# The attention matrix build taken chunk by chunk, with its bias row accumulated inside it, on one Trainium2 chip

## The chip, the cores and the metric

The kernel runs on all 8 cores of one Trainium2 chip. The 16 batch elements are shared out, two to a core; each core works through its two sequences of 4096 tokens one after the other, and the cores don't exchange data. The time is device microseconds of the slowest core. Lower is better.

## What is computed

The reference, cut to what matters here (D = 1024, 16 heads of 64, bias terms kept):

```
x = x + 0.5 * ffn(layernorm(x))          # 1024 -> 64 -> per-channel MLP -> 1024
y = layernorm(x)
q = y @ Wq + bq ;  k = y @ Wk + bk
pooled_q = softmax-weighted sum of q over the sequence, per head
pooled_k = softmax-weighted sum of k * pooled_q, per head
x = x + (pooled_k * q) @ Wt + bt + q
x = x + 0.5 * ffn(layernorm(x))
```

The two pooled vectors are one per sequence, so the attention's output for a whole sequence is a product with one matrix: y @ M + row, with M = Wq @ (diag(p) Wt + I), where p holds pooled_k (itself a product with pooled_q) for the 1024 channels, and row the same built from the biases.

## The kernel before, in words

Each sequence is taken in three phases. Phase A goes over 8 tiles of 512 tokens: first feed-forward, statistics, scores. Phase B works on the whole sequence: softmax, pooling, the key side, and then the **build** of M. Phase C goes over the 8 tiles again and multiplies the tokens by M, adds, does the second feed-forward and writes the output. Each engine's program is written out by hand in its own order; semaphores (`S["name"]`, counted up by the producer, `wait_ge` at the consumer) tie them together.

The build, at the end of phase B:

- VectorE scales the 8 chunks of 128 rows of Wt (held in `r1_s`, 1024 columns) by `p_s[:, 2, c]` (line 906, semaphore `v_Tm`), writes 66 further columns of each chunk (line 909, `v_T`; they give M's products with the feed-forward input and the moments), and then, after all eight, adds the identity block to each chunk (line 914, `v_T`). In the profile `r1_s` and `r2_s` both read `r_s`, since they share a buffer.
- TensorE waits for all 16 counts of `v_T`. It then makes M in 24 groups u = 3c + g: c is the block of 128 rows of M, g the column group (512, 512 and 66 columns, `cgrp(g)`). A group is 8 matmuls over the chunks j into bank `pb[u % 4]` (line 513, `p_m`), with the centred Wq in `r2_s` as the weights.
- ScalarE copies the even groups to `m_s` (line 1116, `s_me`), VectorE the odd ones (line 920, `v_me`). From u = 4 on TensorE waits for the copy of group u - 4 before it writes the bank.
- When all 24 are copied, TensorE makes `mg_s` in 3 column groups, each in bank `pb[g]`: rows 0 to 64 are the 65-row product of the first feed-forward's output matrix with M (line 522, 8 matmuls), row 96 the bias row (line 525, 8 matmuls with a one-column weight from `colb_s`, and line 527, one matmul that adds `wx_s` row 96). VectorE copies the 65 rows (line 925, `v_mg`), ScalarE the one row (line 1121, `s_mg`). TensorE waits for both before phase C.
- Phase C's `products` (lines 535 to 556) write banks 0 to 3 and, for 66 columns, bank 4 or 5; after the 8 matmuls over `m_s` (line 548) comes the one over `mg_s` (line 555).

`r2_s` is loaded by SyncE's queue from a centred copy in DRAM (`wqc_d`), `r1_s` by GpSimd's (`wt_l`), both ahead of the build. GpSimd's queue waits for `v_mg` and `s_mg` before it loads the next sequence's Wq over `r1_s`; the loads of the next sequence's tokens follow, each after `v_x3` of its tile. In phase C the output goes through `ob_s`, which lies over `r2_s`.

## Time and profile before

| | |
|---|---|
| Median of 3 runs | 1010.5 us (1009.74 to 1011.83) |
| The profiled execution, its own time | 1008.25 us |
| Its span, slowest core (core 7) | 1006.7 us |
| Spans of the eight cores | 1002.8 to 1006.7 us |
| TensorE busy on that core | 735.5 us, 73% |
| VectorE busy | 558.6 us, 55% |
| ScalarE busy | 340.0 us, 34% |

The profiled execution is one run, and its time is 1.55 us more than the span of its slowest core. Times inside it count from the span's start on the core named. In the rows PE is TensorE's matmuls, PEld its weight loads, DVE VectorE, ACT ScalarE, POOL GpSimd and SP SyncE. Matmuls overlap, so one's recorded duration is longer than the distance between two starts; the distance is what counts in a stream. PEclk is the granted clock of TensorE: 0.50 is 1.2 GHz and 1.00 is 2.4 GHz.

### The profile page before, as it was taken

Reading aid. Unit: us, or ns where it says so; the run is one execution under the profiler, and the core shown is the slowest. Engines: PE = TensorE matmul, PEld = TensorE weight load, DVE = VectorE, ACT = ScalarE, POOL = GpSimd, SP = SyncE. Lnnn points to the kernel's source line nnn. Section 1 sums busy time; section 2 is a strip of 40 time slices with the busy share of each in tenths; the row PEclk is TensorE's granted clock in tenths of the full one; section 3 lists DMA queues with packets and bytes.
Section 4 is the critical chain, followed back from the end, with each engine's and each line's share of the span. In section 5 each row is a group of like instructions: output and inputs, shape, how many; then the busy total and the mean of one; then the engine's idle time right before and its main releaser. Section 6 shows DMA issues by size and latency. Waiting matters only on the chain.

```text
span 1006.7 us, 16412 instructions; the slowest of 8 cores (1002.8 to 1006.7 us)
## 1 busy us (share of the span) xinstructions
PE 735.5 (73%) x5198; PEld 361.9 (36%) x5198; DVE 558.6 (55%) x1531; ACT 340.0 (34%) x675; POOL 29.3 (3%) x41
## 2 busy tenths in 40 slices
PE   0367777645459999999985778655449999999995
PEld 0154534213324444444432333213324444444441
DVE  3527577742242256666665687763242246666666
ACT  0458687430001122222223788550001123222221
POOL 1000000000000000000000100000000000000000
PEclk9977776655569999999995555556568999999996
DMA  5999780004300414888899990000700001222224
GB/s 166 173 181 169 124 141 1 1 1 79 90 1 1 64 22 106 172 172 167 173 181 213 160 165 2 1 0 15 154 1 1 1 2 63 98 91 85 85 84 167
DMA packets 37447, 89.88 MB, mean 89 GB/s; under 512 B 3506, under 2 KB 11954, under 8 KB 36724
## 3 DMA queue, kind: packets, MB, share of 16 engines
q0 software_dynamic: 25632, 44.34, 30.8%
q1 hardware_dynamic: 11732, 44.50, 11.9%
q8 instruction: 45, 0.74, 0.3%
q14 instruction: 38, 0.31, 0.1%
HBM read 97.51 MB, written 35.65 MB: 132 GB/s over the span
## 4 chain that ended last, share of the span: by engine, by line
PE 59%; DVE 17%; issue 10%; ACT 8%; DMA 3%; DVEq 1%; POOLq 1%; ACTq 0%; POOL 0%; SPq 0%
PE pb L548 22%; PE pb L335 8%; PE pb L513 6%; DVE xN_s L782 6%; ACT junk_s L1040 5%; PE pb L564 3%; PE pb L555 3%; PE pb L403 3%; DVE hbuf_s L691 2%; PE pb L433 2%; DMA wxt_s<-woutT_l 2%; PE pb L551 2%; PE pb L491 1%; PE pb L458 1%; DVE r_s L989 1%
## 5 line engine op out<-in xcount | busy, mean ns | idle before, releaser
L1040 ACT ACTIVATE junk_s<-xN_s 128x1024 bf16<-128x1024 bf16 x192 | 202.9, 1057 | 256.0 <-DVE xN_s L935 218.9
L548 PE MATMUL pb<-m_s,xT_s 128*128 128x512 bf16 x1024 | 257.7, 380 | 1.2 <-DVE mg_s L925 1.2
L935 DVE SCALAR_TENSOR_TENSOR xN_s<-pb,stat_r,xN_s 128x512 bf16<-128x512 f32 x128 | 96.0, 750 | 134.8 <-PE pb L555 134.8
L335 PE MATMUL pb<-hbuf_s,w2d_s 128*128 128x256 bf16 x512 | 118.0, 315 | 34.8 <-DVE hbuf_s L691 34.7
L691 DVE TENSOR_SCALAR hbuf_s<-sT_s,inner_s,nb_s 128x256 bf16<-128x256 bf16 x512 | 136.5, 346 | 8.4 <-ACT sT_s L1055 8.4
L548 PEld LDWEIGHTS pb<-m_s,xT_s 128*128 128x128 bf16 x1024 | 95.8, 97 | 121.0 <-issue 13.3
L551 PE MATMUL pb<-m_s,xT_s 128*128 128x66 bf16 x512 | 99.0, 193 | 0.0
L782 DVE TENSOR_TENSOR xN_s<-pb,xN_s 128x512 bf16<-128x512 f32 x128 | 83.4, 687 | 13.8 <-PE pb L403 10.5
L335 PEld LDWEIGHTS pb<-hbuf_s,w2d_s 128*128 128x128 bf16 x512 | 50.0, 100 | 104.8 <-issue 93.6
L403 PE MATMUL pb<-wx_s,gte_s 65*128 65x512 bf16 x128 | 66.5, 543 | 25.8 <-DVE xN_s L782 24.8
L989 DVE TENSOR_TENSOR r_s<-pb,xN_s 128x512 f32<-128x512 f32 x128 | 81.5, 680 | 6.6 <-PE pb L564 5.1
L513 PE MATMUL pb<-r_s 128*128 128x512 bf16 (+1 forms) x384 | 64.4, 331 | 14.0 <-DVE r_s L914 14.0
L551 PEld LDWEIGHTS pb<-m_s,xT_s 128*128 128x128 bf16 x512 | 49.4, 96 | 7.9 <-issue 0.3
L555 PE MATMUL pb<-mg_s,gte_s 97*128 97x512 bf16 x128 | 48.7, 380 | 0.0
L513 PEld LDWEIGHTS pb<-r_s 128*128 128x128 bf16 x384 | 29.8, 100 | 48.5 <-issue 20.8
L1116 ACT ACTIVATE m_s<-pb 128x512 bf16<-128x512 f32 (+1 forms) x24 | 11.4, 473 | 104.1 <-PE pb L513 104.1
L564 PE MATMUL pb<-wx_s,go_s 64*128 64x512 bf16 x128 | 42.8, 424 | 3.2 <-ACT go_s L1062 2.6
L920 DVE CAST m_s<-pb 128x512 bf16<-128x512 f32 (+1 forms) x24 | 12.9, 536 | 52.9 <-PE pb L513 52.9
L379 PE MATMUL pb<-wa_s,xT_s 128*128 128x82 bf16 x512 | 35.5, 260 | 9.1 <-DVE st_s L769 4.2
L403 PEld LDWEIGHTS pb<-wx_s,gte_s 65*128 65x128 bf16 x128 | 13.2, 105 | 72.5 <-issue 71.5
L1110 ACT ACTIVATE xs_s<-xs_s 128x512 f32<-128x512 f32 x4 | 2.5, 636 | 103.7 <-DVE xs_s L821 103.7
L379 PEld LDWEIGHTS pb<-wa_s,xT_s 128*128 128x128 bf16 x512 | 32.9, 137 | 12.9 <-issue 12.9
(179 smaller groups left out, 667.2 us busy)
## 6 DMA issues: line engine op xcount, KB each, us to landing
out<-r_s SPq DMA_DIRECT2D x64, 512.0 KB, 3.3
xN_s<-xN POOLq DMA_DIRECT2D x16, 1024.0 KB, 23.6
xT_s<-xT POOLq DMA_DIRECT2D x8, 1024.0 KB, 16.6
r_s<-wqT_l SPq DMA_DIRECT2D x1, 4096.0 KB, 16.6
r_s<-wkT_l POOLq DMA_DIRECT2D x2, 2048.0 KB, 29.4
r_s<-wq_l POOLq DMA_DIRECT2D x2, 2048.0 KB, 16.6
m_s<-wk_l POOLq DMA_DIRECT2D x2, 2048.0 KB, 15.9
r_s<-wt_l POOLq DMA_DIRECT2D x2, 2048.0 KB, 24.3
```

What stands on the lines that cost most here:

```text
L335: e.matmul(pb[7][:, 0:256], w2d_s[:, h, :], h_s[:, (FI * f + h) % NHS, :], start=(h == 0), stop=(h == FI - 1)).then_inc(S["p_dg"], 1)
L403: e.matmul(pb[u % 2][:], gte_s[0:65, blk(4 * t + u // 2)], wx_s[0:65, half(u % 2)], start=True, stop=True).then_inc(S["p_x1"], 1)
L513: mm = e.matmul(pb[u % 4][:, 0:cs.stop - cs.start], r2_s[:, j, blk(c)], r1_s[:, j, cs], start=(j == 0), stop=(j == NCH - 1))
L548: e.matmul(out[:], xT_s[:, k, c, blk(b)], m_s[:, c, half(v)], start=(c == 0), stop=False)
L551: e.matmul(ext, xT_s[:, k, c, blk(b)], m_s[:, c, D:ME], start=(c == 0), stop=False)
L555: e.matmul(out[:], gte_s[:, blk(4 * k + b)], mg_s[:, half(v)], start=False, stop=True).then_inc(S["p_mm"], 1)
L564: e.matmul(pb[2 * (i % 2) + v][:], go_s[:, blk(b)], wx_s[0:64, half(v)], start=True, stop=True).then_inc(S["p_o"], 1)
L691: e.tensor_scalar(out=h_s[:, n % NHS, :], in0=sT_s[:, f % 2, :], scalar1=inner_s[:, 0, h:h + 1], scalar2=nb1_s[:, h:h + 1], op0=ALU.mult, ...
L782: e.tensor_tensor(out=xN_s[:, b, half(u % 2)], in0=pb[u % 2][:], in1=xN_s[:, b, half(u % 2)], op=ALU.add).then_inc(S["v_x1"], 1)
L935: e.scalar_tensor_tensor(out=xN_s[:, nb, half(v)], in0=pb[pair + v][:], scalar=stats["r1"][:, nb:nb + 1], in1=xN_s[:, nb, half(v)], op0=AL ...
L989: e.tensor_tensor(out=ob_s[:, slot, half(v)], in0=pb[pair + v][:], in1=xN_s[:, nb, half(v)], op=ALU.add).then_inc(S["v_x3"], 1)
L1040: e.activation(out=junk_s[:], in_=xN_s[:, nb, :], func=AF.Square, bias=0.0, scale=1.0, accum_out=stats[key][:, nb:nb + 1]).then_inc(S["s_s ...
```

## The change

Three things, once per sequence:

1. VectorE adds the identity block of chunk c - 1 right after it has scaled chunk c, and before the 66 further columns of chunk c. `v_T` so reaches 2(j + 1) when chunk j is complete.
2. TensorE takes the first four groups (u = 0 to 3, banks 0 to 3) side by side: for each chunk j it waits for `v_T` of that chunk alone and issues one matmul for each of the four. The 8 matmuls per column group of the bias row follow within the same loop, into row 96 of banks 4, 5 and 6, after a first matmul each with `oneb_s` and `wx_s`; a new semaphore `p_row` tells that they are done. Groups 4 to 23 are as before. ScalarE copies the three bias rows after its copy of u = 2.
3. The 65-row product goes to banks 5, 6 and 7. TensorE's wait for `s_mg` stands ahead of it, and its wait for `v_mg` has moved into phase C, behind the first 8 matmuls of the first block.

```diff
--- before.py
+++ after.py
@@ -150,7 +150,7 @@
              "v_pm", "p_tp", "v_mx", "v_mc", "v_nb", "v_nd", "p_bc", "v_sub", "s_exp", "v_dn",
              "v_er", "p_dn", "v_rd", "p_pool", "v_px", "v_ms", "v_nm", "v_pxc", "p_pxt", "v_pxt",
              "p_pw", "v_mk", "p_sel", "v_pa", "v_p", "v_wka", "p_wk", "v_ck", "p_wgk", "v_wgk",
-             "p_ks", "v_Tm", "v_T", "p_m", "s_me", "v_me", "p_mg", "v_mg", "s_mg",
+             "p_ks", "v_Tm", "v_T", "p_m", "s_me", "v_me", "p_row", "p_mg", "v_mg", "s_mg",
              "p_mm", "v_x2", "v_ext", "v_t2", "v_q2", "v_var2", "s_ln2", "s_r2", "v_sw", "p_o",
              "v_x3", "d_ob0", "d_ob1", "d_ob2", "d_ob3"]
     for t in range(NT):
@@ -497,37 +497,45 @@
             spread(3 * si + 2)
             project(si, 1)
 
-            e.wait_ge(S["v_T"], 2 * NCH * (si + 1))
             e.wait_ge(S["ld_wqc"], 16 * (si + 1))
             e.wait_ge(S["v_p"], 2 * si + 2)
-            for c in range(NCH):
+            for g in range(3):
+                cs = cgrp(g)
+                e.matmul(pb[4 + g][96:97, 0:cs.stop - cs.start], oneb_s[96:97, 0:1],
+                         wx_s[96:97, cs], start=True, stop=False)
+
+            for j in range(NCH):
+                e.wait_ge(S["v_T"], 2 * NCH * si + 2 * (j + 1))
+                for u in range(4):
+                    c, cs = u // 3, cgrp(u % 3)
+                    mm = e.matmul(pb[u][:, 0:cs.stop - cs.start], r2_s[:, j, blk(c)],
+                                  r1_s[:, j, cs], start=(j == 0), stop=(j == NCH - 1))
+                    if j == NCH - 1:
+                        mm.then_inc(S["p_m"], 1)
                 for g in range(3):
-                    u = 3 * c + g
-                    if u >= 4:
-                        if u % 2 == 0:
-                            e.wait_ge(S["s_me"], 12 * si + u // 2 - 1)
-                        else:
-                            e.wait_ge(S["v_me"], 12 * si + u // 2 - 1)
                     cs = cgrp(g)
-                    for j in range(NCH):
-                        mm = e.matmul(pb[u % 4][:, 0:cs.stop - cs.start], r2_s[:, j, blk(c)],
-                                      r1_s[:, j, cs], start=(j == 0), stop=(j == NCH - 1))
-                    mm.then_inc(S["p_m"], 1)
+                    mm = e.matmul(pb[4 + g][96:97, 0:cs.stop - cs.start], colb_s[:, 0, j:j + 1],
+                                  r1_s[:, j, cs], start=False, stop=(j == NCH - 1))
+            mm.then_inc(S["p_row"], 1)
+            for u in range(4, 3 * NCH):
+                c, cs = u // 3, cgrp(u % 3)
+                if u % 2 == 0:
+                    e.wait_ge(S["s_me"], 12 * si + u // 2 - 1)
+                else:
+                    e.wait_ge(S["v_me"], 12 * si + u // 2 - 1)
+                for j in range(NCH):
+                    mm = e.matmul(pb[u % 4][:, 0:cs.stop - cs.start], r2_s[:, j, blk(c)],
+                                  r1_s[:, j, cs], start=(j == 0), stop=(j == NCH - 1))
+                mm.then_inc(S["p_m"], 1)
             e.wait_ge(S["s_me"], 12 * (si + 1))
             e.wait_ge(S["v_me"], 12 * (si + 1))
+            e.wait_ge(S["s_mg"], 3 * (si + 1))
             for g in range(3):
                 cs = cgrp(g)
-                nw = cs.stop - cs.start
                 for c in range(NCH):
-                    e.matmul(pb[g][0:65, 0:nw], wxt_s[:, c, :], m_s[:, c, cs],
-                             start=(c == 0), stop=(c == NCH - 1))
-                for c in range(NCH):
-                    e.matmul(pb[g][96:97, 0:nw], colb_s[:, 0, c:c + 1], r1_s[:, c, cs],
-                             start=(c == 0), stop=False)
-                e.matmul(pb[g][96:97, 0:nw], oneb_s[96:97, 0:1], wx_s[96:97, cs],
-                         start=False, stop=True).then_inc(S["p_mg"], 1)
-            e.wait_ge(S["v_mg"], 3 * (si + 1))
-            e.wait_ge(S["s_mg"], 3 * (si + 1))
+                    mm = e.matmul(pb[5 + g][0:65, 0:cs.stop - cs.start], wxt_s[:, c, :],
+                                  m_s[:, c, cs], start=(c == 0), stop=(c == NCH - 1))
+                mm.then_inc(S["p_mg"], 1)
 
         def bank_free(si, i, v):
             if i >= 2:
@@ -550,6 +558,8 @@
                     if v == 1:
                         e.matmul(ext, xT_s[:, k, c, blk(b)], m_s[:, c, D:ME],
                                  start=(c == 0), stop=False)
+                if k == 0 and b == 0:
+                    e.wait_ge(S["v_mg"], 3 * (si + 1))
                 if v == 1:
                     e.matmul(ext, gte_s[:, blk(4 * k + b)], mg_s[:, D:ME], start=False, stop=True)
                 e.matmul(out[:], gte_s[:, blk(4 * k + b)], mg_s[:, half(v)],
@@ -902,17 +912,19 @@
             e.tensor_mul(p_s[:, 2, :], p_s[:, 1, :], p_s[:, 0, :]).then_inc(S["v_p"], 1)
             e.wait_ge(S["v_p"], 2 * si + 2)
             e.wait_ge(S["ld_wt"], 16 * (si + 1))
-            for c in range(NCH):
-                e.tensor_scalar(out=r1_s[:, c, 0:D], in0=r1_s[:, c, 0:D],
-                                scalar1=p_s[:, 2, c:c + 1], scalar2=None,
-                                op0=ALU.mult).then_inc(S["v_Tm"], 1)
-                e.scalar_tensor_tensor(out=r1_s[:, c, D:ME], in0=y0_s[:, c, :],
-                                       scalar=p_s[:, 2, c:c + 1], in1=wa_s[:, c, 0:NX],
-                                       op0=ALU.mult, op1=ALU.add).then_inc(S["v_T"], 1)
-            for c in range(NCH):
-                e.wait_ge(S["v_Tm"], NCH * si + c + 1)
-                e.tensor_tensor(out=r1_s[:, c, blk(c)], in0=r1_s[:, c, blk(c)], in1=eyeb_s[:],
-                                op=ALU.add).then_inc(S["v_T"], 1)
+            for c in range(NCH + 1):
+                if c < NCH:
+                    e.tensor_scalar(out=r1_s[:, c, 0:D], in0=r1_s[:, c, 0:D],
+                                    scalar1=p_s[:, 2, c:c + 1], scalar2=None,
+                                    op0=ALU.mult).then_inc(S["v_Tm"], 1)
+                if c > 0:
+                    e.wait_ge(S["v_Tm"], NCH * si + c)
+                    e.tensor_tensor(out=r1_s[:, c - 1, blk(c - 1)], in0=r1_s[:, c - 1, blk(c - 1)],
+                                    in1=eyeb_s[:], op=ALU.add).then_inc(S["v_T"], 1)
+                if c < NCH:
+                    e.scalar_tensor_tensor(out=r1_s[:, c, D:ME], in0=y0_s[:, c, :],
+                                           scalar=p_s[:, 2, c:c + 1], in1=wa_s[:, c, 0:NX],
+                                           op0=ALU.mult, op1=ALU.add).then_inc(S["v_T"], 1)
             for u in range(1, 24, 2):
                 c, g = u // 3, u % 3
                 cs = cgrp(g)
@@ -922,7 +934,7 @@
             for g in range(3):
                 cs = cgrp(g)
                 e.wait_ge(S["p_mg"], 3 * si + g + 1)
-                e.tensor_copy(out=mg_s[0:65, cs], in_=pb[g][0:65, 0:cs.stop - cs.start]).then_inc(
+                e.tensor_copy(out=mg_s[0:65, cs], in_=pb[5 + g][0:65, 0:cs.stop - cs.start]).then_inc(
                     S["v_mg"], 1)
 
         def phase_c(si):
@@ -1110,16 +1122,18 @@
                 e.activation(out=scores, in_=scores, func=AF.Exp, bias=0.0, scale=1.0).then_inc(
                     S["s_exp"], 1)
             for u in range(0, 24, 2):
-                c, g = u // 3, u % 3
-                cs = cgrp(g)
+                c = u // 3
+                cs = cgrp(u % 3)
                 e.wait_ge(S["p_m"], 24 * si + u + 1)
                 e.activation(out=m_s[:, c, cs], in_=pb[u % 4][:, 0:cs.stop - cs.start],
                              func=AF.Copy, bias=0.0, scale=1.0).then_inc(S["s_me"], 1)
-            for g in range(3):
-                cs = cgrp(g)
-                e.wait_ge(S["p_mg"], 3 * si + g + 1)
-                e.activation(out=mg_s[96:97, cs], in_=pb[g][96:97, 0:cs.stop - cs.start],
-                             func=AF.Copy, bias=0.0, scale=1.0).then_inc(S["s_mg"], 1)
+                if u == 2:
+                    e.wait_ge(S["p_row"], si + 1)
+                    for g in range(3):
+                        cs = cgrp(g)
+                        e.activation(out=mg_s[96:97, cs],
+                                     in_=pb[4 + g][96:97, 0:cs.stop - cs.start], func=AF.Copy,
+                                     bias=0.0, scale=1.0).then_inc(S["s_mg"], 1)
 
         def phase_c(si):
             def sq(k, b):
```

On TensorE the order at the start of the build is, in the kernel before (`r12_s` is the buffer of `r1_s` and `r2_s`, `pb0` to `pb7` the banks):

```order
L458 MATMUL pb7<-onesf_s,hbuf_s 128x1 x7
L513 MATMUL pb0<-r12_s 128x512 [waits sem_v_T,sem_ld_wqc,sem_v_p]
L513 MATMUL pb0<-r12_s 128x512 x7
L513 MATMUL pb1<-r12_s 128x512 x8
L513 MATMUL pb2<-r12_s 128x66 x8
L513 MATMUL pb3<-r12_s 128x512 x8
L513 MATMUL pb0<-r12_s 128x512 [waits sem_s_me]
```

In the changed kernel the same place reads as follows; the seven rows from line 511's wait on, with lines 511 and 517, come eight times, and then line 527 goes on with group 4:

```order
L458 MATMUL pb7<-onesf_s,hbuf_s 128x1 x7
L504 MATMUL pb4<-wx_s,oneb_s 1x512 [waits sem_ld_wqc,sem_v_p]
L504 MATMUL pb5<-wx_s,oneb_s 1x512
L504 MATMUL pb6<-wx_s,oneb_s 1x66
L511 MATMUL pb0<-r12_s 128x512 [waits sem_v_T]
L511 MATMUL pb1<-r12_s 128x512
L511 MATMUL pb2<-r12_s 128x66
L511 MATMUL pb3<-r12_s 128x512
L517 MATMUL pb4<-r12_s,colb_s 1x512
L517 MATMUL pb5<-r12_s,colb_s 1x512
L517 MATMUL pb6<-r12_s,colb_s 1x66
L511 MATMUL pb0<-r12_s 128x512 [waits sem_v_T]
```

The bias row's matmuls have moved from the build's end to its first part, and the wait for `v_T` has become eight waits for a chunk each.

On VectorE the scaling in the kernel before alternates between lines 906 and 909, and all eight identity blocks (line 914) come together behind it:

```order
L906 TENSOR_SCALAR r12_s<-r12_s,p_s 128x1024 [waits sem_v_p,sem_ld_wt]
L909 SCALAR_TENSOR_TENSOR r12_s<-y0_s,p_s,wa_s 128x66
L906 TENSOR_SCALAR r12_s<-r12_s,p_s 128x1024
L909 SCALAR_TENSOR_TENSOR r12_s<-y0_s,p_s,wa_s 128x66
L906 TENSOR_SCALAR r12_s<-r12_s,p_s 128x1024
```

In the changed kernel it starts so:

```order
L917 TENSOR_SCALAR r12_s<-r12_s,p_s 128x1024 [waits sem_v_p,sem_ld_wt]
L925 SCALAR_TENSOR_TENSOR r12_s<-y0_s,p_s,wa_s 128x66
L917 TENSOR_SCALAR r12_s<-r12_s,p_s 128x1024
L922 TENSOR_TENSOR r12_s<-r12_s,eyeb_s 128x128 [waits sem_v_Tm]
L925 SCALAR_TENSOR_TENSOR r12_s<-y0_s,p_s,wa_s 128x66
```

The identity block of a chunk (line 922, line 914 before) now stands one chunk behind its scaling.

## Rows read from the trace of the kernel before

**Rows 1.** The page's part 2: busy share of 40 slices, in tenths.

```profile
PE   0367777645459999999985778655449999999995
...
PEclk9977776655569999999995555556568999999996
DMA  5999780004300414888899990000700001222224
```

**Rows 2.** Waits from 283 to 345 us: total, times, longest.

```profile
PE pb L513 <- DVE r_s L914: 7.0, 1, 7.0
```

**Rows 3.** Line 513: what its engine sat idle for (us, times).

```profile
  DVE r_s L914: 14.0, 2
```

**Rows 4.** VectorE in order of time, the scaling: start, duration, work.

```profile
289.46 0.49 DVE L906 TENSOR_SCALAR r_s<-r_s,p_s 128x1024 bf16<-128x1024 bf16 x1 [0.18 <-DVE p_s L902]
289.86 0.28 DVE L909 SCALAR_TENSOR_TENSOR r_s<-y_s,p_s,wa_s 128x66 bf16<-128x66 bf16 x1
290.06 0.48 DVE L906 TENSOR_SCALAR r_s<-r_s,p_s 128x1024 bf16<-128x1024 bf16 x1
290.45 0.28 DVE L909 SCALAR_TENSOR_TENSOR r_s<-y_s,p_s,wa_s 128x66 bf16<-128x66 bf16 x1
...
294.22 1.16 DVE L914 TENSOR_TENSOR r_s<-r_s,eyeb_s 128x128 bf16<-128x128 bf16 x8
```

**Rows 5.** Chain that ended last, from 283 to 345 us: start, duration.

```profile
295.74 31.91 PE pb L513 x184
```

**Rows 6.** TensorE in order of time, start of the build, core 7.

```profile
295.74 4.85 PE L513 MATMUL pb<-r_s 128*128 128x512 bf16 x11 [7.00 <-DVE r_s L914]
```

**Rows 7.** TensorE in order of time, from 328 to 338 us.

```profile
328.58 1.89 PE L522 MATMUL pb<-m_s,wxt_s 128*65 128x512 bf16 x8 [0.70 <-ACT m_s L1116]
330.39 1.89 PE L525 MATMUL pb<-r_s,colb_s 128*1 128x512 bf16 x8
332.21 0.37 PE L527 MATMUL pb<-wx_s,oneb_s 1*1 1x512 bf16 x1
...
336.48 0.45 PE L522 MATMUL pb<-m_s,wxt_s 128*65 128x66 bf16 x8
336.86 0.40 PE L525 MATMUL pb<-r_s,colb_s 128*1 128x66 bf16 x8
...
337.96 0.59 PE L548 MATMUL pb<-m_s,xT_s 128*128 128x512 bf16 x2 [0.58 <-DVE mg_s L925]
```

**Rows 8.** Groups from 289 to 342 us: busy, mean ns, idle before.

```profile
L925 DVE CAST mg_s<-pb 65x512 bf16<-65x512 f32 x2 | 1.4, 687 | 7.8 <-PE pb L527 7.8
L1121 ACT ACTIVATE mg_s<-pb 1x512 bf16<-1x512 f32 x2 | 1.2, 590 | 7.7 <-PE pb L527 7.7
```

**Rows 9.** DMA issues from 230 to 300 us: size, time to landing.

```profile
r_s<-wt_l POOLq DMA_DIRECT2D x1, 2048.0 KB, 24.5
r_s<-wqc_d SPq DMA_DIRECT2D x1, 2048.0 KB, 14.3
```

**Rows 10.** Core 7 by stretches: length, TensorE busy, clock, DMA.

```profile
256.50:260.00 3.50, 3.42 (x128) 0.50 0.99 193
...
300.50:301.00 0.50, 0.50 (x4) 0.83 0.00 0
330.40:332.30 1.90, 1.90 (x10) 1.00 0.00 0
...
761.00:761.50 0.50, 0.50 (x3) 0.53 0.00 0
```

**Rows 11.** Core 4: the stretch in which the clock rose.

```profile
300.25:300.50 0.25, 0.25 (x3) 0.91 0.00 0
```

**Rows 12.** Core 4: TensorE's start of the same build.

```profile
295.91 1.44 PE L513 MATMUL pb<-r_s 128*128 128x512 bf16 x3 [7.01 <-DVE r_s L914]
```

**Rows 13.** Chain between the two sequences, from 530 to 548 us.

```profile
535.75 9.65 DMA out<-r_s
```

## The prediction

> **What bounds the kernel now.** I read the two lines of slices first, to see what kind of stretch the build lies in, then the list of waits around it, then the engines in order of time.
>
> In the slices TensorE stands at 9 tenths in two long stretches, which are the builds' second half and phase C of either sequence, and the clock is full there [rows 1]. Just ahead of each is a slice or two with TensorE at 4 to 7 tenths and the clock near half: phase B, in which small steps hand over from engine to engine. So the change acts where nothing overlaps, and what it saves there moves the whole of phase C forward.
>
> The list of waits names the place: TensorE sat idle 7.0 us in front of the build until VectorE had written the last identity block [rows 2], and 14.0 us in the two sequences together [rows 3]. VectorE itself waited 0.18 us, for its own `p_s`, and for nothing else. It starts scaling at 289.46, and its two instructions for a chunk are 0.60 us apart from the next chunk's (289.46 to 290.06); the eight identity blocks follow at 294.22 and take 1.16 us [rows 4]. They end at 295.38 and TensorE starts at 295.74 [rows 6], so 0.36 us pass from the last write to the first matmul. From there the chain of the end lies on TensorE without a break for 31.91 us [rows 5]; the copies of the groups are hidden.
>
> Behind it, TensorE waits 0.70 us for the last copy to `m_s`, does the three column groups with their bias rows, waits another 0.58 us for the copies to `mg_s`, and starts phase C at 337.96 [rows 7]. All of this is on the path too.
>
> **The change, part by part.**
>
> *The early start.* The first matmul of the loop wants chunk 0 complete. VectorE's new order is scaling 0, further columns 0, scaling 1, identity 0. By the starts that are recorded [rows 4], scaling 1 begins at 290.06 and the instruction behind it at 290.45. An identity block takes 1.16 / 8 = 0.145 us in a row of them, and the last one ends 0.07 us after its slot (a recorded 0.215 us), so it is written by 290.67. With the same 0.36 us TensorE starts at 291.03, **4.71 us sooner**. The following chunks come every 0.60 + 0.145 = 0.74 us. TensorE needs far longer for each: at 1.2 GHz eleven matmuls took 4.85 us, so the distance is (4.85 - 0.63) / 10 = 0.42 us, 0.63 being about the last one's length [rows 6], and a chunk has five of 512 columns: over 2.1 us. Even at 2.4 GHz (0.216 us from start to start, from the eight of 330.39 below) it is over 1.1 us. TensorE is never behind VectorE again. Its other two waits are over: Wt landed 24.5 us after an issue at 238 us, `wqc_d` 14.3 us after one at 244 us [rows 9]. The three matmuls with `oneb_s` stand ahead of the wait for chunk 0 and can start when `v_p` comes, at some 289.4; at 0.42 us each for the wide two they end before 291. I cost them at nothing; without that cover they would be 0.9 us.
>
> *The tail.* From the first 65-row matmul to phase C went 337.96 - 328.58 = 9.38 us [rows 7]. What remains of it is two groups of eight wide matmuls, 8 x 0.216 = 1.73 us each, and one group of eight narrow ones, 336.86 - 336.48 = 0.38 us: 3.84 us. The copies to `mg_s` take 0.69 and 0.59 us for a wide group [rows 8]. VectorE's last one ends some 1.1 us after the last 65-row matmul (one wide copy still under way, one narrow one), and the first eight matmuls of phase C, 1.73 us, now lie in front of the wait for it. The 0.58 us go as well, with 0.6 us to spare; if the cover were gone they would be back. So the tail falls by **5.54 us**. The 0.70 us in front of it stay, since the last copies to `m_s` stay as they are. Banks 5 to 7 are free by then, and ScalarE has read the bias rows long before.
>
> *The bias row's new place.* Its 24 matmuls over the chunks aren't saved but moved: 16 wide ones at 0.216 us and 8 narrow ones at 0.05 us at most make 3.86 us. To this comes what it costs to change between a full weight and a one-column weight. Rows 7 show this: eight matmuls of line 522 start within 1.81 us of line 525's first (330.39 - 328.58), which is 0.08 us more than 8 x 0.216, and so again from line 525 to 527 (1.82 us). In these places the weight load isn't hidden behind the matmul before it. The loop makes such a change twice per chunk, 16 times: 16 x 0.085 = 1.36 us. Together **+5.2 us**. Below, a change could cost nothing (if the 0.08 us belongs to the 65-row weight, which is not used here); above, a whole start-up, 0.38 - 0.216 = 0.16 us, recorded length against distance. That is 1.4 us less or 1.2 us more per sequence. I take 0.085, since it is the same one-column weight.
>
> The Trainium skill has a rule on this that speaks against the change: by its page "TensorEngine Tiling (Array Packing)", Key Properties, "Changing tiling mode (not just tile) drains the TensorE". The trace agrees that a change costs something, 0.08 us here, and that is already in the sum.
>
> *Copies.* ScalarE gets three copies between u = 2 and u = 4, 0.59 + 0.59 + some 0.22 us. They start when the loop is done, and u = 4 takes TensorE 1.73 us; its copy then waits perhaps 0.1 us, and the bank is wanted again only at u = 8. Nothing.
>
> *The clock.* The clock is at 1.2 GHz when the build starts and rises in it: on core 7 in the half microsecond from 300.50 (0.83 means a rise at about 300.67, 4.9 us after the start) and at about 761.47, 5.1 us after 756.34; the shortest with full records is core 4, where it rose at about 300.3 [rows 11] after a start at 295.91 [rows 12], 4.4 us. Each microsecond at the low level costs half a microsecond of work. If it again rises 4.4 to 5.1 us after the start, the term is zero, and that is what I take: nearly all of the new loop's time is wide matmuls without a gap, as before.
>
> *Sum.* Per sequence -4.71 - 5.54 + 5.2 = -5.05 to -5.1 us, twice: **-10.2 us**. Against the profiled execution that is 1008.25 - 10.2 = 998.05; its time lay 2.25 us below the median of the runs, and by that median it is 1010.5 - 10.2 = **1000.3 us**. Everything behind the build starts from events that move with it (the loads of the second sequence wait for `v_x3` of each tile), so I carry all of it to the end.
>
> **The rivals.**
>
> *A late rise of the clock.* The rise might come at the time it came before, not after the same delay: 4.7 us more at the low level, 2.35 us a sequence. 1000.3 + 4.7 = 1005.0 us. For it: the delays of the trace aren't all alike, so the start alone doesn't set the moment. Against it: they scatter by only 0.7 us.
>
> *One-column matmuls don't raise the clock (slower).* In the loop two fifths of the streamed columns (1090 of 2692 a chunk) are the bias row's, whose weight is one column. TensorE being busy isn't enough for a rise: from 256.5 to 260.0 it was busy for 3.42 us with 128 matmuls of 16 columns, and the clock stayed at 0.50 [rows 10]. If the clock stays low for the whole loop, its 8 chunks take 8 x (5 x 0.42 + 0.3) = 19.2 us in place of 8 x 1.33 = 10.6, and the rise comes some 4.7 us later still; against the forecast's 2.35 us for a delay of 4.7 that is 8.6 us more a sequence, so +3.5 against before: 1010.5 + 7 = 1017.5 us. It decides once the low stretch is 10 us longer than now in each sequence. Against it: the bias row alone, from 330.4 to 332.3, left the clock at 1.00 [rows 10], and its matmuls are 512 columns long, not 16. The skill, in "TensorE: Matmul & The Clock Gate", Part 4, says of transposes that they don't count as busy in the same way, so a kind of matmul that doesn't count is possible; no run here shows it of these.
>
> *The first sequence's gain is lost between the sequences.* There the chain lies for 9.65 us on an output transfer [rows 13], while the DMA engines are at 8 to 9 tenths [rows 1]. If those transfers kept to their own time, 5.1 us would go: 1005.4 us. Against it: each of them is issued on an event of phase C, and they would be issued 5.1 us sooner.
>
> *The start isn't early.* If something else held the first matmul (a wait that I read wrongly), the tail and the bias row cancel to 0.3 us a sequence and the time stays within 0.2% of before, at 1009.9. The waits listed at the place name VectorE alone.
>
> **How the numbers follow.** The forecast 0.68, the late clock 0.13, the loss between the sequences 0.06, the clock held low 0.09, no early start 0.04. A measurement of this kernel can tell about 0.2%, 2 us. The first three are faster: 0.87; the others are slower 0.09 and the same 0.04. The forecast's own range comes from the price of a change of weights, 2.7 us below and 2.4 above, and some 1 us for the clock's scatter: 997 to 1003.5. Down to 996.5 and up to 1005.5 takes in the two cases at 1005 and leaves 0.13 outside, and some of the forecast's edges.
>
> **What the changed kernel's profile would show.** The idle time ahead of the build's first matmul, in front of chunk 0's wait, ends 1.6 us after the first scaling starts instead of 6.3 us after; no further wait for VectorE in the loop; in each chunk, starts 0.30 us apart where the weight changes its kind; the clock at 1.00 some 4.4 to 5.1 us after the first matmul over chunk 0; phase C's first matmul right behind the last 65-row one, and its first over `mg_s` without a wait; the distance from there to phase C down from 48.5 us (289.46, the first scaling, to 337.96) to 43.4, in both sequences. I am wrong if the clock rises later than 6 us after the start, if a change of weights costs over 0.16 us, or if the second sequence doesn't start 5 us sooner.

## The result, and the profile after

The changed kernel takes 1007.37 us, the median of 8 runs (1004.24 to 1008.33), the kernel before on the same chip 1010.55, the median of 6. The ratio is 0.9963, with a 95% interval of 0.9949 to 0.9977. It is faster by 3.7 us where 10.2 were forecast; 1007.37 lies above the range of 996.5 to 1005.5, and nearer to no change than to the forecast. (Runs in which one die was held at a lower clock are left out of the medians and the ratios, here and below.)

The cores of the changed kernel, where those of before all lay between 1002.8 and 1006.7 us:

```profile
core 0: 999.4 us, clock 0.801
...
core 2: 994.5 us, clock 0.807
core 3: 999.2 us, clock 0.801
...
core 6: 1006.8 us, clock 0.797
core 7: 997.3 us, clock 0.806
```

They now lie 12.3 us apart, and the time is that of the slowest, core 6. So core 6 is read beside core 2. First the build on core 6, TensorE in order of time (start, duration, line, shapes, matmuls, idle time before and who ended it), from the last step ahead of it to phase C:

```profile
287.09 3.55 PE L458 MATMUL pb<-onesf_s,hbuf_s 128*128 128x1 f32 x16 [1.54 <-DVE hbuf_s L871]
291.33 1.06 PE L504 MATMUL pb<-wx_s,oneb_s 1*1 1x512 bf16 x3 [0.69 <-DVE p_s L912]
292.71 1.50 PE L511 MATMUL pb<-r_s 128*128 128x512 bf16 x4 [0.32 <-DVE r_s L922]
294.14 1.07 PE L517 MATMUL pb<-r_s,colb_s 128*1 128x512 bf16 x3
295.14 1.52 PE L511 MATMUL pb<-r_s 128*128 128x512 bf16 x4
...
297.59 1.29 PE L511 MATMUL pb<-r_s 128*128 128x512 bf16 x4
298.81 0.63 PE L517 MATMUL pb<-r_s,colb_s 128*1 128x512 bf16 x3
299.37 0.86 PE L511 MATMUL pb<-r_s 128*128 128x512 bf16 x4
```
```profile
331.21 3.88 PE L536 MATMUL pb<-m_s,wxt_s 128*65 128x512 bf16 x24 [0.81 <-ACT m_s L1128]
334.92 1.89 PE L556 MATMUL pb<-m_s,xT_s 128*128 128x512 bf16 x8
336.65 0.38 PE L565 MATMUL pb<-mg_s,gte_s 97*128 97x512 bf16 x1
```

In the kernel before, line 458 stood here on core 7:

```profile
285.19 3.54 PE L458 MATMUL pb<-onesf_s,hbuf_s 128*128 128x1 f32 x16 [1.54 <-DVE hbuf_s L861]
```

The 7.00 us of idle time in [rows 6] are 0.32 here. The first matmul over chunk 0 starts at 292.71, 5.62 us after line 458's; before it was 295.74 - 285.19 = 10.55. So the start is 4.93 us sooner, 4.71 were forecast. From 331.21 on, the two wide and the one narrow group go straight over into phase C at 334.92, and line 565 (the one that waits for `v_mg`) follows without idle time: 3.71 us where [rows 7] have 9.38. The chunks follow each other at 1.2 GHz by 2.45 us (297.59 - 295.14), and TensorE doesn't wait for VectorE again.

From VectorE's first scaling to phase C it now takes 43.1 us in the mean of the sixteen builds (8 cores, two sequences), where it took 48.4. So at the place of the change 5.4 us a sequence are saved, 10.7 in both, a little more than forecast. What is missing was lost elsewhere.

In this core the clock rose at 298.5, 5.8 us after the start of the build (length, TensorE busy and matmuls, granted clock, DMA share, GB/s):

```profile
298.00:298.50 0.50, 0.50 (x4) 0.50 0.00 0
298.50:299.00 0.50, 0.50 (x4) 0.98 0.00 0
```

In phase C of the second sequence, which starts at 795.71 here, these stretches stand 78 to 86 us behind that start:

```profile
874.01:875.01 1.00, 1.00 (x7) 1.00 0.00 0
875.01:876.01 1.00, 0.63 (x6) 1.00 0.00 0
876.01:877.01 1.00, 0.43 (x2) 1.00 0.00 0
877.01:878.01 1.00, 1.00 (x5) 1.00 0.96 389
879.51:880.51 1.00, 1.00 (x4) 0.50 0.00 0
881.01:882.01 1.00, 1.00 (x3) 0.50 0.00 0
```

And the same places, as far behind phase C's start at 785.04, on core 2:

```profile
863.34:864.34 1.00, 1.00 (x7) 1.00 0.00 0
864.34:865.34 1.00, 0.63 (x6) 1.00 0.00 0
865.34:866.34 1.00, 0.43 (x2) 1.00 0.00 0
866.34:867.34 1.00, 1.00 (x5) 1.00 0.96 389
868.84:869.84 1.00, 1.00 (x7) 1.00 0.00 0
870.34:871.34 1.00, 1.00 (x11) 1.00 0.00 0
```

TensorE does the same on both: busy for 0.63 and 0.43 of two microseconds, in which it waits for the feed-forward's VectorE part, and then without a gap. But on core 6 the clock falls to 0.50 behind this place and stays there for 3.4 us, with TensorE busy all the while; on core 2 it doesn't. Such a drop costs half its length, 1.7 us. Counting stretches at 0.50 inside phase C over all cores, in the first 186 us of it (somewhere from 187 to 196 us the clock goes down for good in every kernel, as phase C runs out):

| Kernel | Drops in first phase C, mean | Second | From phase C's start to the last write, second sequence, us |
|---|---|---|---|
| Before (8 cores) | 1.0 | 0 | 204.4 |
| Changed, the four cores where the clock rose 5.7 us or more into the second build | | 1 each, all at +83 us | 206.1 |
| Changed, the other four (rise at 2.7 to 3.2 us) | | 0 | 204.5 |
| Changed, all | 1.6 | 0.5 | 205.3 |

The rise after the build's start, 3.5 to 5.1 us before, now comes either at 2.7 to 3.2 or at 5.7 to 6.1. Of the sixteen builds nine have the late rise, and it is in these sequences that the additional drops lie. Cores 1, 6 and 7 have it in both. Of the 12.3 us between core 6 and core 2 it makes some 6.6: 1.6 us longer a build (38.5 us against 36.9), twice, and a drop more in either phase C. The rest lies in the small steps ahead of either build, and these can outweigh the clock: core 7 has the late rise and the additional drop in both sequences too and takes 997.3 us.

A second difference is at the very end. From VectorE's last write to the end of the span it takes 4.8 to 5.4 us on every core, where before it took 3.4 to 3.9. The DMA queues of core 3 in its last 9 us, and its issues in the last 6 (number, KB each, us to landing):

```profile
q1 hardware_dynamic: 576, 2.10, 56.5%
q8 instruction: 1, 0.02, 1.1%
```
```profile
out<-r_s SPq DMA_DIRECT2D x2, 512.0 KB, 4.8
```

q8 loads code. One load of 16 KB falls in here, 5.8 to 6.7 us before the end on the eight cores. Before, the last load of 16 KB came 32 to 33 us before the end (one of 8 KB follows at 14); the changed program has one load more, 46 in place of 45.

### The profile page after: what moved, and what is told of

It is laid out like the page before. It is cut to its first block, busy times and chain, and to the rows that moved or that the text cites. A ratio compares the mean times of both kernels' runs of the same rounds, so it can differ in the third digit from the quotient of the medians.

```text
span 1006.8 us, 16425 instructions; the slowest of 8 cores (994.5 to 1006.8 us)
## 1 busy us (share of the span) xinstructions
PE 743.2 (74%) x5198; PEld 363.5 (36%) x5198; DVE 558.4 (55%) x1531; ACT 339.1 (34%) x675; POOL 29.4 (3%) x41
## 4 chain that ended last, share of the span: by engine, by line
PE 62%; DVE 17%; issue 10%; ACT 7%; DMA 3%; DVEq 1%; POOLq 1%; ACTq 0%; POOL 0%; SPq 0%
PE pb L556 23%; PE pb L335 9%; DVE xN_s L792 5%; PE pb L527 5%; ACT junk_s L1052 3%; PE pb L403 3%; PE pb L574 3%; PE pb L565 3%; DVE hbuf_s L701 3%; PE pb L433 2%; DMA wxt_s<-woutT_l 2%; PE pb L511 2%; PE pb L559 2%; PE pb L491 1%; PE pb L458 1%
## 5 line engine op out<-in xcount | busy, mean ns | idle before, releaser
L556 PE MATMUL pb<-m_s,xT_s 128*128 128x512 bf16 x1024 | 260.8, 383 | 0.0
L527 PE MATMUL pb<-r_s 128*128 128x512 bf16 (+1 forms) x320 | 48.6, 313 | 0.0
L932 DVE CAST m_s<-pb 128x512 bf16<-128x512 f32 (+1 forms) x24 | 12.7, 536 | 54.2 <-PE pb L527 37.9
L1052 ACT ACTIVATION_READ_ACCUMULATOR junk_s<-xN_s 128x1 f32 x192 | 35.8, 186 | 0.0
```

Source lines behind the costliest of these rows:

```text
L527: mm = e.matmul(pb[u % 4][:, 0:cs.stop - cs.start], r2_s[:, j, blk(c)], r1_s[:, j, cs], start=(j == 0), stop=(j == NCH - 1))
L556: e.matmul(out[:], xT_s[:, k, c, blk(b)], m_s[:, c, half(v)], start=(c == 0), stop=False)
L1052: e.activation(out=junk_s[:], in_=xN_s[:, nb, :], func=AF.Square, bias=0.0, scale=1.0, accum_out=stats[key][:, nb:nb + 1]).then_inc(S["s_s ...
```

## The experiments

All ratios are to the kernel before on the same chip. "Filled" means three extra matmuls per tile in phase C.

| Kernel | Median us | Ratio | Interval | Drops, first and second phase C | Last write to end, us | Code stalls, us |
|---|---|---|---|---|---|---|
| Before, once more (one run) | 1009.9 | | | 1.0 and 0 | 3.5 | 5.6 |
| Changed | 1007.37 | 0.9963 | 0.9949 to 0.9977 | 1.6 and 0.5 | 5.05 | 5.4 |
| Early start alone | 1004.97 | 0.9953 | 0.9940 to 0.9965 | 1.6 and 0.9 | 5.0 | 6.2 |
| Tail and bias row alone | 1015.66 | 1.0056 | 1.0043 to 1.0069 | 3.0 and 2.0 | 3.5 | 5.5 |
| Before, phase C delayed | 1017.52 | 1.0076 | 1.0060 to 1.0092 | 2.0 and 1.0 | 5.0 | 4.5 |
| Changed, code moved on | 1004.08 | 0.9935 | 0.9920 to 0.9950 | 1.4 and 0.25 | 3.6 | 4.4 |
| Before, filled | 1008.39 | 0.9983 | 0.9972 to 0.9994 | 0 and 0 | 3.6 | 3.9 |
| Early start alone, filled | 997.52 | 0.9875 | 0.9854 to 0.9896 | 0 and 0 | 3.7 | 2.8 |
| Tail and bias row alone, filled | 1006.76 | 0.9967 | 0.9955 to 0.9979 | 0 and 0 | 3.5 | 5.3 |
| Changed, filled | 995.67 | 0.9854 | 0.9838 to 0.9869 | 0 and 0 | 3.7 | 3.0 |
| The same once more | 996.51 | 0.9866 | 0.9849 to 0.9883 | 0 and 0 | 3.6 | 3.2 |
| The same, gap ahead of the build filled too | 996.14 | 0.9854 | 0.9835 to 0.9872 | 0 and 0 | 3.55 | 3.4 |

Drops are means over the eight cores of the profiled execution, those within the first 186 us of phase C and at least 3.4 us long. On one core of the early start alone a second drop runs into the end of phase C and isn't counted.

Code stalls are a second thing that the runs move, and it isn't the clock. In phase B line 491 issues 288 narrow matmuls with line 493, and TensorE stops in between once or twice, for 0.7 to 5 us at a time, without waiting for any engine; in the second sequence of the kernel before, the changed and the filled changed kernel, a code load of 16 KB on q8 lies in 39 of 40 such stops. On core 6, in the changed kernel and in its filled form, the waits of this stage are (in total, times, longest; "issue" is time in which TensorE waited for nothing that the profile shows; line 496 is line 491 there):

```profile
PE pb L491 <- issue: 6.0, 2, 3.4
```
```profile
PE pb L496 <- issue: 3.1, 1, 3.1
```

The column gives their total in the second sequence, the mean of cores; in the kernel before it was 5.7. In the first sequence it is 5.5 to 6.5 in every form.

**The kernel before, once more.**

> The kernel before once more, unchanged, for its spread. Theory A (the clock's drops in phase C): one drop of 3.4 us in the first sequence's phase C and none in the second's on every core, as in the first profile; the rise 4.1 to 5.1 us after the build's start; start of the last steps ahead of the build at 283.6 us in the mean of cores, within 1 us. Theory N (noise ahead of the build, the 2.2 us by which the changed kernel reached it later): that mean moves by 1 to 3 us from one execution to the next of the same kernel.

One drop in the first sequence, none in the second, on all cores again. The build started at 295.4 us in the mean of cores, 1.2 us later than in the first profile, so the stretch ahead of it does move by such amounts without any change; but single cores reached it between 292.9 and 298.6. The mean of the eight spans is the same, 1004.9 and 1005.1 us, while the slowest core is 1.7 us slower. Nothing in this can make up for the 6.5 us between forecast and result.

**The two parts, each alone.** The early start alone keeps the bias row and both waits at the tail (cut, against the kernel before):

```diff
-            e.wait_ge(S["v_T"], 2 * NCH * (si + 1))
             e.wait_ge(S["ld_wqc"], 16 * (si + 1))
             e.wait_ge(S["v_p"], 2 * si + 2)
+            for j in range(NCH):
+                e.wait_ge(S["v_T"], 2 * NCH * si + 2 * (j + 1))
+                for u in range(4):
...
```

> The early start alone: VectorE's new order and the first four groups chunk by chunk; the bias row, its banks and the waits at the tail as in the kernel before. Theory A (the saving is real, part is lost to drops of the clock in phase C, whose number hangs on when phase C starts): build starts 4.9 us sooner after the last step ahead of it, tail 9.4 us, so 9.8 us less over two sequences without the losses; on cores where the clock rises 5.9 us after the start two drops in the first phase C and one in the second, 1.7 us each; slowest core about 1005 to 1007 us. Theory T (the saving itself is lost on a transfer between the sequences or at the end): no drops beyond the one of before, phase C and what follows longer in its DMA waits by 5 us.

It came to 1004.97 us. The build starts sooner as said, and the tail takes 9.4 us. The drops are there: 1.6 and 0.9 a core. That speaks for theory A, though the places (108 and mostly 183 us behind phase C's start in the first sequence, 131 or 156 in the second) and the rise are others than expected: most cores had the early rise, at 2.4 to 3.2 us, and had the drops all the same, while core 7, with a rise at 6 us, had those of the kernel before. So the moment of the rise after the build's start doesn't tell whether a sequence will have them. What does is read further below.

The other part alone:

```diff
             for j in range(NCH):
-                e.wait_ge(S["v_T"], 2 * NCH * si + 2 * (j + 1))
+                if j == 0:
+                    e.wait_ge(S["v_T"], 2 * NCH * (si + 1))
```

with VectorE's scaling in the order of before.

> The tail and the bias row as in the changed kernel, but no early start: VectorE scales in the order of before and TensorE waits for all of it. Theory A: build starts as in the kernel before, the clock rises 4.1 to 5.1 us after it, the build takes 37.9 us and the tail 3.7, together 0.5 us less than before a sequence; drops in phase C as in the kernel before, one in the first sequence; about 1009 to 1011 us. Theory B (the moved bias row itself brings the extra drops): drops as in the changed kernel, 2 us slower than before.

1015.66 us, 0.56% slower than before. Theory A's time is missed. Theory B had a slowdown, but of 2 us and with the drops of the changed kernel, and here there are more. Build and tail took 41.7 us, 0.3 us less than before, near the 0.5 expected. But the first sequence had three drops on every core, at about 59, 110 and 185 us (59, 134 and 185 on core 4), and the second two, at 59 and 158 or 182. Four drops more than before are 6.8 us; by build and tail this form should lie 0.6 us under the kernel before, and it lay 5.6 above it, 6.2 us apart. The first 185 us of phase C of core 5 in the kernel before, and then in this one (first and second sequence; the clock in the third column from the right):

```profile
336.00:521.00 185.00, 169.27 (x1027) 0.99 0.63 140
797.00:982.00 185.00, 170.22 (x1034) 1.00 0.17 69
```
```profile
338.00:523.00 185.00, 169.26 (x1010) 0.98 0.65 138
799.00:984.00 185.00, 172.07 (x1028) 0.98 0.17 69
```

TensorE has the same work in both; the mean clock goes from 0.99 and 1.00 to 0.98 and 0.98. What was left open is whether the drops come with the moved bias row (theory B) or with when phase C starts.

**The kernel before, with phase C delayed.** No code of the change is in it:

```diff
             e.wait_ge(S["v_mg"], 3 * (si + 1))
             e.wait_ge(S["s_mg"], 3 * (si + 1))
+            for _ in range(8):
+                e.matmul(pb[4][:], eyeb_s[:], wa_s[:].rearrange("p c n -> p (c n)")[:, 0:512],
+                         start=True, stop=True)
```

> The kernel before with TensorE held 1.73 us longer ahead of phase C, by eight extra matmuls of 512 columns on constants into bank 4, once per sequence; nothing else is changed. Theory A: phase C starts elsewhere against the clock's changes and gets other drops, as the early start alone has (two and one in the sequences in place of one and none): 3.5 us for the matmuls and 1.7 us for each drop more, about 1013 to 1017 us. Theory C (the drops come from the changed code, its banks or its bias row, not from when phase C starts): the drops stay as before, 1013.4 us and none of the rest.

1017.52 us, and drops of two and one on every core. Core 5, its two phases C in the same stretches as above, with the clock in the third column from the right:

```profile
340.00:525.00 185.00, 169.72 (x1014) 0.98 0.63 136
800.00:985.00 185.00, 171.46 (x1039) 0.99 0.17 66
```

That decides between A and C: a start of phase C that is 1.7 us later, by matmuls that have nothing to do with the change, brings drops that the kernel before didn't have. 3.45 us are the extra matmuls, 3.4 two more drops, and 1.5 the code load, which falls into the last transfer here too; together 8.35, measured 7.7 by the ratio (0.76% of 1009.6).

**What the number of drops goes with.** The profiles of the seven runs without extra matmuls in the tiles of phase C can be laid side by side: 56 cores, each with two sequences. The distance from the rise of the clock in the build to the first matmul of phase C puts them in order, whatever the kernel:

| From the rise to phase C's start, us | First phase C: cores, drops | Second phase C: cores, drops | Which kernels |
|---|---|---|---|
| 36.2 to 36.4 | 8 cores, 2 each | 6 cores, 1 each | changed; changed, code moved on |
| 36.7 to 37.0 | 8 cores, 3 each | 8 cores, 2 each | tail and bias row alone |
| 37.2 to 38.1 | 26 cores, 1 each | 27 cores, none | before, twice; changed; code moved on; early start alone |
| 38.7 to 39.6 | 14 cores, 2 each (1 on one) | 15 cores, 1 each | early start alone; before, delayed |

There is no exception but the one core whose second drop runs into phase C's end. Kernels with and without the moved bias row, and with and without the early start, stand in the same row of the table with the same drops. Moving the code alone leaves a core's drops to the same distance too. So nothing here asks for drops that a part of the change brings of itself. This was read from the traces afterwards; the delay is the one run that moved phase C's start on purpose.

**Phase C filled.** Three extra matmuls on constants, where TensorE is idle anyway:

```diff
         def ffn_sum(f):
             e.wait_ge(S["s_g"], 2 * f)
+            if f % (2 * NT) >= NT:
+                for _ in range(3):
+                    e.matmul(pb[7][:], eyeb_s[:],
+                             wa_s[:].rearrange("p c n -> p (c n)")[:, 0:512],
+                             start=True, stop=True)
             for h in range(FI):
```

> The changed kernel, with three extra matmuls of 512 columns on constants into the bank of the feed-forward sum, ahead of its first wait for VectorE in every tile of phase C, where TensorE stands idle for about 1 us; they change nothing that is read. Theory A: no drop of the clock within the tiles of phase C on any core; 1.7 us less for each drop avoided, so 3.4 to 5 us less than the changed kernel on the slowest cores, about 1003 us. Theory T: phase C's length hangs on its transfers and not on the clock, the time stays at 1007, or is longer by what the extra matmuls take (16 x 0.65 us at most).

995.67 us, by the ratio 1.46% or 14.7 us under the kernel before. No core has a drop, all cores lie between 986.5 and 991.3 us, and from phase C's start to the last write it takes 204.3 us on each. The place between two tiles on core 0, in order of time (line 335 are the extra matmuls, line 340 the feed-forward's, line 561 the next tile's), and in stretches:

```profile
861.84 0.60 PE L579 MATMUL pb<-wx_s,go_s 64*128 64x512 bf16 x2
862.37 0.82 PE L335 MATMUL pb<-wa_s,eyeb_s 128*128 128x512 bf16 x3
863.03 1.04 PE L340 MATMUL pb<-hbuf_s,w2d_s 128*128 128x256 bf16 x8
864.36 2.06 PE L340 MATMUL pb<-hbuf_s,w2d_s 128*128 128x256 bf16 x8 [0.29 <-DVE hbuf_s L706]
```
```profile
862.70:863.70 1.00, 1.00 (x10) 1.00 0.00 0
863.70:864.70 1.00, 0.71 (x6) 1.00 0.00 0
...
866.90:867.90 1.00, 1.00 (x6) 1.00 0.09 16
```

What was idle is now filled, apart from 0.29 us, and phase C is no longer than it was without drops: the extra matmuls cost nothing.

About 1003 us were expected, and it came 7 us lower. So the drops are not all that this edit took away. Against the changed kernel the mean of cores, over all the runs, fell from 1000.3 to 990.9 us, 9.4 us. The 2.1 drops a core are 3.6 of them. The extra matmuls also lengthen the code: the last load of 16 KB now comes 17 us before the end, which gives 1.4 us there, and only one code stall is left in the second sequence where there were two, which gives 2.4. (That the code's length does this is shown for the end, by moving the code alone, below; for the stalls it is argued.) The remaining 2 us are not traced. And the slowest core lies 2.6 us above the mean of cores in place of 5.2.

The same in the kernel before:

> The kernel before with the same three extra matmuls per tile of phase C. Theory A: it has one drop of the clock in the first sequence's phase C and none in the second's, so filling gives it 1.7 us, and perhaps 2.5 us more that the filled changed kernel also showed between the sequences: 1005.5 to 1008 us. Against it the filled changed kernel (995.7 us) is then 10 to 12 us faster, what the sum of the prediction gave for the change alone. Theory F (the filling itself brings most of the 11.7 us between the changed kernel and its filled form, whatever the drops): it is 11 us faster than before here too, about 998 us.

1008.39 us, ratio 0.9983, 1.7 us less: theory F falls, and theory A's one drop is there, without the further 2.5 us. Against this kernel the filled changed one has 0.9854 / 0.9983 = 0.9871, which is 13.0 us; the second time 0.9866 / 0.9983, 11.8 us. The prediction's sum was 10.2, and the place of the change gives 10.7. Another 0.8 us (3.9 against 3.0 or 3.2) are the code stalls, which have nothing to do with the change itself; the rest is within the intervals.

**The parts alone, filled.**

> The early start alone, with the three extra matmuls per tile of phase C that keep the clock up there. If the parts add once the drops are out of the way: build starts 4.9 us sooner a sequence, tail as before, so 9.8 us less than the filled kernel before (which was 1.7 us under the kernel before): about 998 us. If the early start is worth less than its 4.9 us for a reason apart from the drops: above 1001 us.

> The moved bias row and wait without the early start, with the same extra matmuls. Without them this form was 5.7 us slower than before, with two drops in either sequence. If those drops were all of it: build and tail together 41.7 us in place of 42.05, no drops, so 0.4 us less a sequence than the filled kernel before: about 1007.5 us. If the moved bias row costs time in another place: 1010 us and more.

> The filled changed kernel once more, beside the two forms with one part each: 0.985 of the time before, 994 to 997 us; against the filled kernel before 0.987. If the two parts add, its saving is the sum of those of the early start alone and of the tail alone, both filled, within 2 us.

997.52, 1006.76 and 996.51 us. From 0.9983 to 0.9875 the early start is worth 10.9 us (expected 9.8); from 0.9983 to 0.9967 the tail with the moved bias row 1.6 us (expected 0.8, the intervals overlap); their sum is 12.5, and the whole change 11.8. The parts add, within the intervals, once the clock stays up. The code stalls differ between these forms too (2.8 and 5.3 us, and 3.9 in the filled kernel before), so each part is good to some 1.4 us beside its interval. The tail and bias row alone had three drops in the first sequence without the extra matmuls, not two as written ahead of its run; the form that was 0.56% slower is 0.33% faster with the same edit of phase C. So the moved bias row cost nothing that shows but the drops.

**The code moved on.**

```diff
         e.wait_ge(S["v_ones"], 1)
+        for _ in range(60):
+            e.matmul(pb[0][:, 0:1], onesf_s[:], onesf_s[:, 0:1], start=True, stop=True)
```

> The changed kernel with 60 extra one-column matmuls at TensorE's very start, where it is idle waiting for the first weights; they move the program's code on by their length. Theory I (the last output transfer ends 1.5 us late because an instruction load of 16 KB falls into it): that load comes some 10 us or more before the end, and from the last write to the end it takes 3.5 us again in place of 5.05. Rival: the output transfer is slower for another reason that came with the change, and it stays at 5 us.

The last code load of 16 KB now comes 32 to 33 us before the end; the last 6 us of core 3 have packets of q1 alone, and the output lands in 3.4 us:

```profile
q1 hardware_dynamic: 532, 1.92, 74.8%
...
out<-r_s SPq DMA_DIRECT2D x3, 512.0 KB, 3.4
```

From the last write to the end it is 3.6 us on the mean of cores in place of 5.05. The time is 1004.08 us, ratio 0.9935 against 0.9963 for the changed kernel, 2.8 us less, each good to 1.5 us. 1.5 of them are seen at the end; the drops are somewhat fewer (1.4 and 0.25), which is worth about another 0.8, and the code stalls are 1.0 shorter.

**The gap ahead of the build filled too.**

```diff
+            for _ in range(3):
+                e.matmul(pb[0][:], eyeb_s[:], wa_s[:].rearrange("p c n -> p (c n)")[:, 0:512],
+                         start=True, stop=True)
             e.wait_ge(S["ld_wqc"], 16 * (si + 1))
```

> The filled changed kernel (extra matmuls in phase C) with three further extra matmuls of 512 columns in the 2 us ahead of the build in which TensorE waits for VectorE. Theory A: phase C has no drops as before; the clock may rise sooner in the build, up to 2 us sooner and 1 us less a sequence, and the first matmul of the build is at most 0.3 us later: 993.5 to 996 us. Rival: nothing in the rise changes, or the first matmul is held by the extra ones, and it is 0 to 1 us slower than without them.

996.14 us, no different from the filled kernel. The rise still comes at 2.8 to 3.1 or at 5.3 to 6.2 us. Three matmuls in that gap don't move it.

## Why the prediction was wrong

*Where TensorE waits, and for whom: right.* The 14.0 us of [rows 3] are gone.

*The early start, -4.71 us: right, -4.93 measured.*

*The tail, -5.54 us: right.* 9.44 us in the mean of cores became 3.71, -5.73.

*The bias row's new place, +5.2 us: right.* Build by the mean of cores 32.6 us before, 37.9 after, +5.3. At 2.4 GHz a chunk takes 1.34 us (on core 7, 299.24 to 300.58), where I had 1.33; a change of weights costs 0.10 us, not 0.085. The Trainium skill's page "TensorEngine Tiling (Array Packing)", Key Properties, has a change of tiling mode drain TensorE; the trace shows these 0.10 us at a change of weights, and no more.

*The clock in the build, term zero: right in the mean, wrong in kind.* I expected a rise 4.4 to 5.1 us after the start. It came at 2.7 to 3.2 in seven builds and at 5.7 to 6.1 in nine. The mean, 4.6 us, is that of before. But a core with a late rise in both loses 1.2 us against the mean, and the slowest core is what counts.

*"Everything behind the build starts from events that move with it, so I carry all of it to the end": this is the step that failed.* The events do move with it, and the work behind the build is the same. But TensorE's clock in phase C isn't tied to these events. I had read it as full throughout, from a line of tenths [rows 1], and had not looked at what keeps it there. In each tile there is a place where TensorE is idle for a microsecond, and whether the clock falls behind it hangs on when the place comes, counted from the rise in the build. Moving phase C against that rise, by the change or by a plain delay, changes how many of these places do it. The other half of the step is the code: a load of 16 KB, which the longer program brought into the last 6 us, isn't an event of phase C either. The signs that I named for being wrong were too coarse for this: one rise of sixteen came later than 6 us, at 6.05, a change of weights cost 0.10 us, and the second phase C began 7.5 us sooner. In the mean of cores the account is, against the mean of the two profiles of before:

| Part | us |
|---|---|
| Start of the first build (4.9 sooner, the rest lies ahead of it) | -3.3 |
| Two builds | +10.6 |
| Two tails | -11.5 |
| From the first phase C to the second build (4.9 sooner; 0.6 drops more are +1.1) | -3.3 |
| Second phase C to the last write (0.5 drops) | +0.9 |
| Last write to the end (the code load) | +1.5 |
| Sum; the means of the spans differ by as much, 1005.0 and 999.8 | -5.1 |

So of the 10.7 us saved at the place of the change, the mean of cores keeps 5.1: 1.9 went to drops, 1.5 to the code load, and 2.1 are not traced to anything (1.6 us in the first row, 0.5 us in the fourth). Ahead of each build lie small steps, line 491's code stalls among them, in which single cores differ by some 5 us from one execution to the next without any change. But the mean of cores over all eight runs, 1000.3 us, is no lower than this one profile's, so part of the 2.1 us may belong to the change.

The rest, from 5.1 us in the mean of cores to 3.7 us in the time, is that the cores now differ: the slowest lies 5.2 us above the mean of cores, the average of the eight runs, and 2.8 in 42 runs of the kernel before, measured beside the experiments. The late rise and the drops in both sequences cost a core some 6 us against one without.

*The rivals.* The late rise of the clock comes nearest in number, at 1005.0, but not in kind: it wanted a rise 4.7 us later than forecast, and in nine builds of sixteen it came 1.3 us later, in the rest sooner. The loss at the transfers between the sequences didn't occur: from phase C's first matmul to the first sequence's last write it takes 208.3 us in the mean of the two profiles before and 209.6 in the changed kernel, of which 1.1 are drops. The one-column matmuls did let the clock rise. That the clock could fall in phase C again was no rival of mine, and neither were code loads.

The Trainium skill's page "TensorE: Matmul & The Clock Gate", Part 1, "A second HAM failure mode", tells of a kernel in which short idle times between groups of matmuls made the clock fall and rise again and cost throughput. The runs agree: with phase C's idle place of 1 us in each tile there were 1 to 5 drops over the two sequences, with the place filled none.

## What to carry to other kernels

Where a stage is bound by TensorE and has a short idle place in every tile, its clock isn't given: look at the granted clock in stretches of a microsecond behind each such place, on several cores, before carrying a saving through to the end. Fill the place with matmuls on constants into a bank that is free, and measure both the kernel before and the changed one so; here the parts of the change added only then. And look at where the code loads fall, in the last transfer and in stages of many short matmuls: any edit that changes the length of the code moves them, an edit that is only meant as a test too.

## What the runs showed that I had not expected

A drop of the clock lasts 3.4 us, costs 1.7, and comes while TensorE is busy, a few microseconds behind an idle place of about 1 us. With the tail and bias row alone, build and tail differ from before by 0.3 us, phase C's start moves by 0.7 us against the rise of the clock (37.5 us in the mean before, 36.8 here), and the number goes from one to five. What in the idle place decides whether one comes is not shown. Three matmuls of 512 columns in the idle place prevented all of them, in all six profiled executions that had them, on all cores.

A code load of 16 KB in the last 6 us delays the last output transfer by 1.5 us: 5.0 us from the last write to the end in the three kernels where it fell there, 3.5 to 3.7 in all others. In line 491's stage the stops around such loads took 2.8 to 6.2 us in the second sequence, by the form, while the 288 matmuls themselves take some 8.
